# Head attention: each half step of a tile becomes score, max tile with its odd half first, score, half the values

## The chip, the cores and the metric

The kernel runs on one core of one Trainium2 chip. The metric is the device time of one execution in microseconds, lower is better.

## What is computed

Two transformer-like layers over `x` of 8 x 1024 x 128 in float32. Only the first layer's attention is touched by the change:

```python
EMBED_DIM = 128; NUM_HEADS = 16; HEAD_DIM = 8; BLOCK = 64
def body(carry, kv):                     # over blocks of 64 keys
    out, m, l = carry
    scores = einsum('bhqd,bhkd->bhqk', Q, K_blk) * SCALE
    m_new = maximum(m, scores.max(axis=-1))
    corr = exp(m - m_new)
    exp_scores = exp(scores - m_new)
    chunk_sum = exp_scores.sum(axis=-1)
    l_new = chunk_sum * corr + chunk_sum
    out_new = out * corr + einsum('bhqk,bhkd->bhqd', exp_scores, V_blk)
...
x = layernorm(x + attention(x)); x = layernorm(x + ffn(x))
x = layernorm(x + causal_attention(x)); x = layernorm(x + soft_moe(x))
```

## The kernel before

The first 1480 of some 2541 us are `head_attention`; the rest (`mlp_causal_experts`) is the same in both kernels.

The 16 heads are in four groups of four (`G = 4`). A batch has `UNITS = 8` units: a unit is one group and one half (512) of the queries. A unit has `NT = 8` tiles of 128 keys. The engines' programs are written out by hand, each in its own order, and meet through semaphores.

In a tile TensorE does three kinds of work:

- **Score** (`score_tile`, L487): for each of the four heads one matmul, 34 rows deep, 128 keys by 512 queries. Heads 0 and 2 lie in rows 0 to 33 (`e = 0`) of the operands, heads 1 and 3 in rows 64 to 97 (`e = 1`); two of the 34 extra rows subtract the row's maximum. ScalarE takes the exponential of each (L415) into `prob`.
- **Max tile** (`max_pair`, L477): twice in a tile, for a later unit, two matmuls of 512 columns, one for each `e`, into `max_ps[half]`. VectorE reduces each max tile: half 0 in L325, half 1 in L328. The first of its two matmuls waits for the reduction that empties its banks (`max_taken`), the second signals (`max_scored`).
- **Values** (`values`, L500): the previous tile's probabilities times `v_pad`, in two halves of four matmuls with 32 columns of weights each, side by side.

Each engine works through its queue in order. Scores go through a ring of three banks (`ring`). `TURNS` lists the turns of the ring in a unit: the 32 scores, and besides a turn after tile 1, 3 and 6 for a piece of the next batch's projections (`("p", i)`) and one after tile 4 for the transposition of the maxima (`("n", 0)`, L507). The projections come only in units 1, 2 and 5 of a batch; in the other units these turns go by unused, and the numbering of the banks goes on as if they had been used. A score waits for the exponential (`exp_done`) of the turn that last used its bank: three turns back, or more where an unused turn lies there.

After the last values of a unit (which stand in tile 0 of the next unit) VectorE copies the accumulator to `oT` (`copy_acc`, L345). It stands in VectorE's queue behind the second reduction of tile 0. The first values of the new unit, in tile 1, wait for this copy (`acc_copied`), since they overwrite the accumulator.

Once a unit VectorE also does `row_maxima` (L336, L338), and in unit 2 of a batch the inverse of the denominators (`den.invert`).

Of the kernel before, what the change touches and what calls it, by code (L numbers as in the profile page):

```python
# [37 lines left out]
def wait(eng, sem, value):  # L38

    if not (isinstance(value, int) and value <= 0):  # L40
        eng.wait_ge(sem, value)
# [14 lines left out]
def head_attention(nc, t, ident, X, scr, loads, pairs, mlp, den):  # L56
# [4 lines left out]
    with ExitStack() as ctx:  # L61
# [41 lines left out]
        def piece_of(b, u, i):  # L103
            v = u + 1 if b == 0 and u < 2 else (None if b == 0 and u == 2 else u)
            return {1: (0, 1, 2), 2: (None, 3, None), 5: (4, 5, None)}.get(v, (None,) * 3)[i]
# [323 lines left out]
        @block.tensor  # L429
        def _(pe):  # L430
            def wait_bank(turn, b, u, last):

                unit = b * UNITS + u
                k, back = TURNS.index(turn), 0
                while True:
                    k -= len(ring)
                    if k < 0:
                        k, back = k + len(TURNS), back + 1
                    kind, n = TURNS[k]
                    v = (u - back) % UNITS  # L440
                    if kind == "n" and last and u - back == UNITS - 1:
                        continue
                    if kind == "p" and (b - (u < back) < 0 or piece_of(b - (u < back), v, n) is None or (last and u >= back)):
                        continue
                    break
                if kind == "s":
                    wait(pe, exp_done, (unit - back) * (NT * G) + (n + 1))
                elif kind == "n":
                    wait(pe, max_copied, unit - back + 2)
                else:  # L450
                    pe.wait_ge(piece_copied, (b + (1 if u >= back else 0)) * PIECES + (piece_of(b - (u < back), v, n) + 1))

            def project(n, j, dst):

                c = j % 2
                if j == 0:
                    pe.wait_ge(x_loaded, n * 16 + 16)
                if j < 4:
                    for _ in range(4 if n == 1 and j == 0 else 1):
                        mm = pe.matmul(dst, w[j // 2][:, :], xt[:, c * CH:(c + 1) * CH], start=True, stop=True)  # L460
                else:
                    for i in range(QT):
                        mm = pe.matmul(dst[:, i * D:(i + 1) * D], xt[:, (c * QT + i) * P:(c * QT + i + 1) * P], w[2][:, :],
                                       start=True, stop=True)
                mm.then_inc(projected, 1)

            def max_pair(n, unit, u, s):

                g, part = u % UNITS // 2, u % 2
                pair, q, half = s // (2 * QT), s // 2 % QT, s % 2  # L470
                if s == 0 and part == 0:
                    pe.wait_ge(stack_loaded[g], n * 96 + 96)
                wait(pe, max_taken, unit * TILES + (s - 1))
                q0 = part * CH + q * P
                for e in range(2):
                    rows = head_rows(2 * pair + e)
                    mm = pe.matmul(max_ps[half][:, e * CH:(e + 1) * CH], q_st[g][rows, pair, q0:q0 + P],  # L477
                                   k_st[g][rows, pair, half * CH:(half + 1) * CH], start=True, stop=True)
                mm.then_inc(max_scored, 1)

            def score_tile(b, u, tile, h, last):

                g, part = u // 2, u % 2
                turn = ("s", tile * G + h)
                rows = head_rows(h)
                wait_bank(turn, b, u, last)
                pe.matmul(ring[bank_of(turn)][:, :], k_st[g][rows, h // 2, tile * P:(tile + 1) * P],  # L487
                          q_st[g][rows, h // 2, part * CH:(part + 1) * CH], start=True, stop=True).then_inc(scored, 1)

            def values(b, unit, u, tile, half):  # L490

                g = u % UNITS // 2
                cols = slice(half * (CH // 2), (half + 1) * (CH // 2))
                if tile == 0 and half == 0:
                    wait(pe, acc_copied, unit)
                    if u % 2 == 0:
                        pe.wait_ge(v_padded, b * NG + (g + 1))
                pe.wait_ge(exp_done, b * (UNITS * NT * G) + ((u * NT + tile) * G + G))
                for h in range(G):
                    mm = pe.matmul(acc[32 * h:32 * h + 32, cols], v_pad[g % 2][:, tile, h, :], prob[:, tile % 2, h, cols],  # L500
                                   start=(tile == 0 and half == 0), stop=(tile == NT - 1 and half == 1), skip_group_check=True)
                if half == 1:
                    mm.then_inc(pv_done, 1)

            def turn_max(unit):
                pe.wait_ge(max_split, unit * 2 + 2)
                pe.transpose(ring[bank_of(("n", 0))][0:TOPS + G * QT, 0:P], max_parts[:, :], ident[:, :]).then_inc(max_turned, 1)  # L507

            pe.wait_ge(w_loaded, 3 * 16)
            for j in range(4):  # L510
                project(0, j, max_ps[j // 2][:, j % 2 * CH:(j % 2 + 1) * CH])
            for j in range(4, PIECES):
                project(0, j, ring[j % 2][:, :])
            pe.wait_ge(piece_copied, PIECES)
            pe.wait_ge(ones_loaded, 8 * 16)
            for s in range(TILES):
                max_pair(0, 0, 0, s)
            for s in range(2):
                max_pair(0, 1, 1, s)
            turn_max(0)  # L520
            for s in range(2, LEAD):
                max_pair(0, 1, 1, s)

            def batch(b, first, last):
                for u in range(UNITS):
                    unit = b * UNITS + u
                    pe.wait_ge(max_placed, (unit + 1) * 64)
                    for tile in range(NT):
                        def ahead_max(h):
                            i = 2 * tile + h  # L530
                            ahead, s = 1 + (i + LEAD) // TILES, (i + LEAD) % TILES
                            if not (last and u + ahead >= UNITS):
                                max_pair(b + (u + ahead) // UNITS, unit + ahead, u + ahead, s)

                        def values_before(half):
                            if tile > 0:
                                values(b, unit, u, tile - 1, half)
                            elif not (first and u == 0):
                                values(b, unit - 1, u - 1, NT - 1, half)

                        ahead_max(0)
                        score_tile(b, u, tile, 0, last)
                        score_tile(b, u, tile, 1, last)
                        ahead_max(1)
                        values_before(0)
                        score_tile(b, u, tile, 2, last)
                        score_tile(b, u, tile, 3, last)
                        values_before(1)
                        if tile == 4 and not (last and u == UNITS - 1):
                            wait_bank(("n", 0), b, u, last)  # L550
                            turn_max(unit + 1)
                        if tile in PIECE_TILES and not last:
                            i = PIECE_TILES.index(tile)
                            if piece_of(b, u, i) is not None:
                                wait_bank(("p", i), b, u, last)
                                project(b + 1, piece_of(b, u, i), ring[bank_of(("p", i))][:, :])
                        if last and u == UNITS - 1 and tile == 1:
                            pe.wait_ge(loads[0][2], len(loads) * 16)
                            pe.wait_ge(max_taken, B * UNITS * TILES)
                            mlp.project(pe, 0)  # L560
                        if last and u == UNITS - 1 and tile == 5:
                            mlp.turn_x1(pe, 0, 0)

            each_batch(pe, batch)
            for half in range(2):
                values(B - 1, B * UNITS - 1, UNITS - 1, NT - 1, half)
# [1342 lines left out]
```

## Time and profile before

| | |
|---|---|
| median of 3 runs | 2543.13 us (2541.91 to 2544.19) |
| profiled execution, its own time | 2542.96 us |
| profiled execution, span | 2541.2 us |
| granted TensorE clock, mean | 0.982 |
| TensorE matmul busy | 2449.6 us (96%) |
| VectorE busy | 1761.8 us (69%) |
| ScalarE busy | 1694.4 us (67%) |

The span runs from the first to the last instruction of the profiled execution; its own time is that of the whole execution. Busy time counts an engine's instructions; a matmul that follows idle time is recorded from its weight load on. In the rows a score or max matmul is one record; two that run side by side in the two row groups are listed as x2 with the time that they cover together. The view of the order of time leaves an engine's idle time out unless it is given in brackets.

### The profile page before, as it was taken

What the parts mean: (1) busy time and instruction counts of PE and PEld (TensorE: products, weight loads), DVE (VectorE), ACT (ScalarE), POOL (GpSimd) and SP (SyncE); (2) the same over time, 40 slices, a digit from 0 to 9 for tenths busy, and PEclk for the clock granted to TensorE, in tenths of its full rate; (3) what the DMA queues carried; (4) which work ended last, traced back from release to release, by engine and by line L of the source; (5) the groups of instructions that cost most, each with busy time, mean ns of one, the idle gap of its engine ahead of it and who ended that gap; (6) DMA issues with size and microseconds to landing.
All of it is one profiled execution on the core that took longest, in us unless ns stands there. A gap on an engine that the chain in (4) does not pass through costs nothing. (4 is left out here: it accounts for less than half of the span.)

```text
span 2541.2 us, 43978 instructions
## 1 busy us (share of the span) xinstructions
PE 2449.6 (96%) x16846; PEld 1211.5 (48%) x16846; DVE 1761.8 (69%) x3005; ACT 1694.4 (67%) x3061; POOL 324.7 (13%) x513
## 2 busy tenths in 40 slices
PE   5999999999999999999999999999999999999986
PEld 2344344444443443443444435555656565665565
DVE  5889888888988898898899723444354544444465
ACT  1788888888888888888888844455555555555543
POOL 0100100101101101001000010111121221212121
PEclk6999999999999999999999999999999999999997
DMA  6222211301302211212110110000000000000000
GB/s 171 72 73 48 92 40 33 106 23 39 101 23 50 90 47 46 72 45 92 40 25 24 31 29 26 13 13 13 13 13 21 13 21 13 21 1 9 1 9 25
DMA packets 56976, 104.33 MB, mean 41 GB/s; under 512 B 8592, under 2 KB 33328, under 8 KB 54576
## 3 DMA queue, kind: packets, MB, share of 16 engines
q1 hardware_dynamic: 56768, 101.52, 13.9%
q8 instruction: 134, 2.20, 0.3%
q14 instruction: 74, 0.61, 0.1%
HBM read 56.90 MB, written 43.55 MB: 40 GB/s over the span
## 5 line engine op out<-in xcount | busy, mean ns | idle before, releaser
L415 ACT ACTIVATE prob<-pair 128x512 f32<-128x512 f32 x2048 | 1110.7, 595 | 254.0 <-PE pair L487 228.5
L325 DVE TENSOR_REDUCE blk_max<-pair 128x2 f32<-128x1024 f32 x512 | 626.4, 1223 | 155.9 <-PE pair L477 147.1
L500 PE MATMUL pair<-prob,v_pad 128*32 128x256 f32 x8192 | 655.0, 391 | 6.8 <-ACT prob L415 0.6
L328 DVE TENSOR_REDUCE blk_max<-pair 128x16 f32<-128x1024 f32 x512 | 621.8, 1215 | 0.0
L477 PE MATMUL pair<-k_stack,q_stack 34*128 34x512 f32 x2048 | 530.4, 463 | 23.7 <-DMA q_stack<-z_scr 12.3
L487 PE MATMUL pair<-q_stack,k_stack 34*128 34x512 f32 x2048 | 541.4, 455 | 0.3
L487 PEld LDWEIGHTS pair<-q_stack,k_stack 34*128 34x128 f32 x2048 | 251.2, 184 | 271.8 <-ACT prob L415 221.4
L477 PEld LDWEIGHTS pair<-k_stack,q_stack 34*128 34x128 f32 x2048 | 214.6, 186 | 243.2 <-issue 168.1
L500 PEld LDWEIGHTS pair<-prob,v_pad 128*32 128x32 f32 x8192 | 161.3, 108 | 309.9 <-issue 156.2
L1398 ACT ACTIVATE hid<-pair,w_g 128x512 f32<-128x512 f32 x128 | 87.3, 687 | 233.6 <-PE pair L1573 233.2
L1573 PE MATMUL pair<-hid,w_h 128*128 128x512 f32 x512 | 230.2, 593 | 0.7 <-ACT hid L1398 0.7
L1573 PE MATMUL pair<-gated,w_h 128*128 128x512 f32 x512 | 228.6, 593 | 0.0
L1573 PEld LDWEIGHTS pair<-gated,w_h 128*128 128x128 f32 x512 | 93.9, 190 | 101.4 <-issue 100.0
L1563 PE MATMUL pair<-x1T,w_w 128*128 128x512 f32 x256 | 124.1, 607 | 17.9 <-ACT silu L1389 14.5
L1573 PEld LDWEIGHTS pair<-hid,w_h 128*128 128x128 f32 x512 | 93.2, 190 | 96.2 <-issue 94.7
L1154 DVE TENSOR_TENSOR pair<-pair,mask 128x128 f32<-128x128 f32 x64 | 19.2, 300 | 170.9 <-PE pair L1611 170.8
L290 POOL TENSOR_TENSOR max_parts<-row_max,zeros 128x16 fp32r<-128x16 f32 x64 | 14.1, 221 | 962.6 <-DVE row_max L338 962.6
L1170 DVE SCALAR_TENSOR_TENSOR pre_d<-pair,row_inv,X 128x128 f32<-128x128 f32 x64 | 22.5, 351 | 129.9 <-PE pair L1647 128.7
L1098 DVE SCALAR_TENSOR_TENSOR gated<-pair,w_s,silu 128x512 f32<-128x512 f32 x64 | 47.7, 745 | 80.6 <-ACT silu L1389 61.2
L1424 ACT ACTIVATE pT<-pair 128x512 f32<-128x512 f32 (+2 forms) x96 | 43.4, 488 | 86.5 <-PE pair L1620 85.7
L1389 ACT ACTIVATE silu<-pair,w_s 128x512 f32<-128x512 f32 x64 | 44.0, 687 | 57.2 <-PE pair L1563 56.8
L1563 PEld LDWEIGHTS pair<-x1T,w_w 128*128 128x128 f32 x256 | 44.4, 191 | 67.8 <-issue 29.6
(188 smaller groups left out, 2318.4 us busy)
## 6 DMA issues: line engine op xcount, KB each, us to landing
q_stack<-q_scr SPq DMA_DIRECT2D x64, 256.0 KB
k_stack<-k_scr SPq DMA_DIRECT2D x64, 256.0 KB
q_scr<-X SPq DMA_DIRECT2D x7, 2048.0 KB, 6.9
k_scr<-X SPq DMA_DIRECT2D x14, 1024.0 KB, 10.3
X<-in_xT SPq DMA_DIRECT2D x8, 512.0 KB, 4.6
q_stack<-maxT SPq DMA_DIRECT2D x256, 4.0 KB
o_scr<-oT SPq DMA_DIRECT2D x256, 16.0 KB
inv<-r_scr SPq DMA_DIRECT2D x16, 256.0 KB, 3.3
```

The costliest lines, as they stand in the source:

```text
L325: dve.tensor_reduce(blk_max[:, u % 2, heads, q, 0], max_ps[half][:, :].rearrange("p (e k) -> p e k", e=2), AX_X, ALU.max).then_inc(max_tak ...
L328: dve.tensor_reduce(blk_max[:, u % 2, heads, q, 1:NBLK], max_ps[half][:, :].rearrange("p (e n k) -> p e n k", e=2, k=KBLK), AX_X, ALU.max) ...
L415: act.activation(prob[:, tile % 2, h, :], ring[bank_of(("s", tile * G + h))][:, :], ACT.Exp, scale=SCALE0).then_inc(exp_done, 1)
L477: mm = pe.matmul(max_ps[half][:, e * CH:(e + 1) * CH], q_st[g][rows, pair, q0:q0 + P], k_st[g][rows, pair, half * CH:(half + 1) * CH], sta ...
L487: pe.matmul(ring[bank_of(turn)][:, :], k_st[g][rows, h // 2, tile * P:(tile + 1) * P], q_st[g][rows, h // 2, part * CH:(part + 1) * CH], s ...
L500: mm = pe.matmul(acc[32 * h:32 * h + 32, cols], v_pad[g % 2][:, tile, h, :], prob[:, tile % 2, h, cols], start=(tile == 0 and half == 0), ...
L1098: dve.scalar_tensor_tensor(gated[:, n, :], banks.bank(name), scales["s2"][:, n:n + 1], silu[:, n % 2, :], ALU.mult, ALU.mult).then_inc(ban ...
L1389: act.activation(silu[:, n % 2, :], banks.bank(name), ACT.Silu, scale=scales["s1"][:, n:n + 1]).then_inc(banks.release(name), 1)
L1398: act.activation(dst[:, m, :], banks.bank(name), ACT.Gelu, scale=scale[:, m:m + 1]).then_inc(banks.release(name), 1)
L1424: act.activation(pT[i % 2][:, p * QT:p * QT + n, :].rearrange("p a b -> p (a b)"), banks.bank(name)[:, 0:n * P], ACT.Copy).then_inc(banks. ...
L1563: pe.matmul(banks.take(pe, name), w[:, n * P:(n + 1) * P], x1T[:, :], start=True, stop=True).then_inc(banks.full(name), 1)
L1573: mm = pe.matmul(bank, w[:, i, m * P:(m + 1) * P], src[:, i, :], start=(i == 0), stop=(i == MC - 1))
```

## The change

The order of TensorE's instructions within a tile. Before: max tile, two scores, max tile, half the values, two scores, half the values. After: twice the same half step of score (even head), max tile, score (odd head), half the values. Within a max tile the odd half (`e = 1`) is issued first.

```diff
@@ max_pair
                 q0 = part * CH + q * P
-                for e in range(2):
+                for e in (1, 0):
                     rows = head_rows(2 * pair + e)
@@ batch, in each tile
-                        ahead_max(0)
-                        score_tile(b, u, tile, 0, last)
-                        score_tile(b, u, tile, 1, last)
-                        ahead_max(1)
-                        values_before(0)
-                        score_tile(b, u, tile, 2, last)
-                        score_tile(b, u, tile, 3, last)
-                        values_before(1)
+                        for half in range(2):
+                            score_tile(b, u, tile, 2 * half, last)
+                            ahead_max(half)
+                            score_tile(b, u, tile, 2 * half + 1, last)
+                            values_before(half)
```

TensorE's program in tile 1 of a unit, before, with what each instruction waits for (L477 max tile, L487 score, L500 values):

```order
L477 MATMUL pair<-k_stack,q_stack 128x512 [waits max_taken]
L477 MATMUL pair<-k_stack,q_stack 128x512
L487 MATMUL pair<-q_stack,k_stack 128x512 [waits exp_done] x2
L477 MATMUL pair<-k_stack,q_stack 128x512 [waits max_taken]
L477 MATMUL pair<-k_stack,q_stack 128x512
L500 MATMUL pair<-prob,v_pad 32x256 [waits exp_done,v_padded,acc_copied]
L500 MATMUL pair<-prob,v_pad 32x256 x3
L487 MATMUL pair<-q_stack,k_stack 128x512 [waits exp_done] x2
L500 MATMUL pair<-prob,v_pad 32x256 [waits exp_done]
L500 MATMUL pair<-prob,v_pad 32x256 x3
```

The same tile of TensorE's program after the change:

```order
L487 MATMUL pair<-q_stack,k_stack 128x512 [waits exp_done]
L477 MATMUL pair<-k_stack,q_stack 128x512 [waits max_taken]
L477 MATMUL pair<-k_stack,q_stack 128x512
L487 MATMUL pair<-q_stack,k_stack 128x512 [waits exp_done]
L500 MATMUL pair<-prob,v_pad 32x256 [waits exp_done,v_padded,acc_copied]
L500 MATMUL pair<-prob,v_pad 32x256 x3
L487 MATMUL pair<-q_stack,k_stack 128x512 [waits exp_done]
L477 MATMUL pair<-k_stack,q_stack 128x512 [waits max_taken]
L477 MATMUL pair<-k_stack,q_stack 128x512
L487 MATMUL pair<-q_stack,k_stack 128x512 [waits exp_done]
L500 MATMUL pair<-prob,v_pad 32x256 [waits exp_done]
L500 MATMUL pair<-prob,v_pad 32x256 x3
```

The second max tile has moved from before the first values to behind them, between the scores of heads 2 and 3; the score of head 1 stands directly before the values that wait for the copy. The programs of the other engines keep their order.

## Rows read from the trace of the kernel before

**Rows 1.** Busy time by stretch, one unit (us; counts in brackets; PEclk granted clock).

```profile
862.48:884.11 21.63, 21.53 (x197) 8.83 (x194) 19.64 (x20) 17.51 (x34) 1.32 (x4) 1.00 0.03 6
```

**Rows 2.** VectorE's copies: all of L345, then single ones (start us, us, engine, line).

```profile
L345 DVE COPY oT<-pair x64: 681/681/691, 86.5 to 1477.0; 128x512 f32<-128x512 f32 x64
...
862.83 0.68 DVE L345 COPY oT<-pair 128x512 f32<-128x512 f32 x1
...
884.46 0.68 DVE L345 COPY oT<-pair 128x512 f32<-128x512 f32 x1
...
907.41 0.68 DVE L345 COPY oT<-pair 128x512 f32<-128x512 f32 x1
...
972.42 0.68 DVE L345 COPY oT<-pair 128x512 f32<-128x512 f32 x1
...
995.97 0.68 DVE L345 COPY oT<-pair 128x512 f32<-128x512 f32 x1
...
1018.97 0.68 DVE L345 COPY oT<-pair 128x512 f32<-128x512 f32 x1
```

**Rows 3.** Order of time, TensorE, tile 0 and parts of tile 1.

```profile
860.01 0.50 PE L477 MATMUL pair<-k_stack,q_stack 34*128 34x512 f32 x2
860.35 0.40 PE L487 MATMUL pair<-q_stack,k_stack 34*128 34x512 f32 x2
860.58 0.40 PE L477 MATMUL pair<-k_stack,q_stack 34*128 34x512 f32 x2
860.91 0.64 PE L500 MATMUL pair<-prob,v_pad 128*32 128x256 f32 x8
861.48 0.50 PE L487 MATMUL pair<-q_stack,k_stack 34*128 34x512 f32 x2
...
862.48 0.50 PE L477 MATMUL pair<-k_stack,q_stack 34*128 34x512 f32 x2
...
863.56 0.64 PE L500 MATMUL pair<-prob,v_pad 128*32 128x256 f32 x8
864.13 0.49 PE L487 MATMUL pair<-q_stack,k_stack 34*128 34x512 f32 x2
```

**Rows 4.** Order of time, VectorE and ScalarE, the same two tiles.

```profile
860.55 1.23 DVE L325 TENSOR_REDUCE blk_max<-pair 128x2 f32<-128x1024 f32 x1 [0.54 <-PE pair L477]
861.69 1.22 DVE L328 TENSOR_REDUCE blk_max<-pair 128x16 f32<-128x1024 f32 x1
...
860.83 2.27 ACT L415 ACTIVATE prob<-pair 128x512 f32<-128x512 f32 x4 [0.20 <-PE pair L487]
...
864.66 1.09 ACT L415 ACTIVATE prob<-pair 128x512 f32<-128x512 f32 x2 [0.27 <-PE pair L487]
```

**Rows 5.** Order of time, tile 2 (PEld: weight load).

```profile
865.12 0.50 PE L477 MATMUL pair<-k_stack,q_stack 34*128 34x512 f32 x2
...
865.46 0.83 PE L487 MATMUL pair<-q_stack,k_stack 34*128 34x512 f32 x2
...
865.79 0.18 PEld L487 LDWEIGHTS pair<-q_stack,k_stack 34*128 34x128 f32 x1 [0.30 <-ACT prob L415]
...
865.82 0.70 PE L477 MATMUL pair<-k_stack,q_stack 34*128 34x512 f32 x2
...
866.46 0.64 PE L500 MATMUL pair<-prob,v_pad 128*32 128x256 f32 x8
```

**Rows 6.** Order of time, TensorE, transposition and tile 5.

```profile
873.38 0.29 PE L507 MATMUL pair<-ident,max_parts 128*48 128x128 f32 x1
873.60 0.51 PE L477 MATMUL pair<-k_stack,q_stack 34*128 34x512 f32 x2
...
874.71 0.64 PE L500 MATMUL pair<-prob,v_pad 128*32 128x256 f32 x8
```

**Rows 7.** Order of time, TensorE, tile 3 of unit 2 of a batch.

```profile
823.75 0.40 PE L487 MATMUL pair<-q_stack,k_stack 34*128 34x512 f32 x2
...
824.60 0.50 PE L477 MATMUL pair<-k_stack,q_stack 34*128 34x512 f32 x2 [0.45 <-DVE blk_max L328]
```

## Prediction

> **What bounds the kernel now.** I first read the busy time of one unit (862.48 to 884.11 us) [rows 1]. TensorE is busy 21.53 of 21.63 us at a granted clock of 1.00 (its 2.4 GHz level), VectorE 19.64, ScalarE 17.51. TensorE sets the pace. Its busy time also hides waits, though, because a matmul's record begins at its weight load, so I went on to the order of time.
>
> The length of a unit is the step between two copies of L345 [rows 2]. A unit without projections takes 21.63 us (862.83 to 884.46). With projections it is 22.95 (unit 5 of a batch), 23.55 (unit 1) and 23.00 (unit 2). There are 64 copies, the first at 86.5 and the last at 1477.0: 1390.5 us in 63 steps. Forty of them are plain, seven are a unit 5, six a unit 1 and six a unit 2: 865 + 161 + 141 + 138 = 1305, and four special steps at the two ends share the other 85.
>
> One tile without any wait [rows 3] runs from 860.01 to 862.48 and takes 2.47 us: max pair 0.34 to the score pair, 0.23 to the next max pair, 0.33 to the values, 0.57 to the second score pair (861.48), then 0.43 for that pair alone and 0.57 for the other values. The first pair of a run of pairs pays 0.10 for its weight load: 0.34 against 0.23. The last pays 0.33 until the values start. Four heads' values take 0.57.
>
> Eight such tiles are 19.76 us and the transposition after tile 4 takes 0.22 (873.38 to 873.60 [rows 6]). The remaining 1.65 us of a unit are waits, and they have two causes.
>
> (a) Tile 1: its first values start 1.08 us after the tile (862.48 to 863.56) instead of 0.90. They wait for the copy, 862.83 + 0.68 = 863.51 [rows 2, 3]. Wait: 0.18.
>
> (b) Where the bank turn of a projection goes by unused (after tiles 1, 3, 6), the next tile's score of head 1 takes the bank of the previous tile's head 3. Tile 2 begins at 865.12, but the second score's weights are loaded only at 865.79, when the exponential of 864.66 (two in 1.09) has ended at 865.75; the values start at 866.46, 1.34 after the tile begins [rows 5]. Wait: 0.43, three times a unit. The max pair behind the blocked score is held up with it. After the transposition (tile 5) the same wait is 0.21 (873.60 to 874.71 is 1.11, not 0.90) [rows 6].
>
> Sum: 0.18 + 3 x 0.43 + 0.21 = 1.68, against 1.65 found.
>
> **The change, worked out.** No instruction is added or removed. Three pairs, then one, become two and two. Rows 0 to 33 and 64 to 97 still alternate, so a score shares its time with the opposite half of a max tile. That such a pair overlaps is in the trace: the blocked score loads at 865.79 while a max matmul's record starts at 865.82, and both max matmuls and the score are through when the values start 0.67 later (0.10 + 0.23 + 0.33) [rows 5].
>
> Streams: the new half is 0.10 + 0.23 + 0.33 = 0.66, then 0.57 of values. A tile is 2 x 1.23 = 2.46, against 2.47. That is 0.01 a tile, 0.05 a unit.
>
> Exponentials. ScalarE starts head 0's exponential 0.48 after its score streams (860.35 to 860.83), head 2's 0.53 after that record starts (864.13 to 864.66, of it 0.10 weight load), and the second of two 0.49 later (1.09 for two of 0.60) [rows 3, 4]. Before: head 2's score starts at 1.47 in the tile, its exponential at 2.00, head 3's at 2.49, done at 3.09. That is 0.62 in the next tile; the load follows 0.05 later and streams at 0.77, where 0.33 was wanted: 0.44, as found. After: head 2's score starts at 1.23, the exponentials at 1.76 and 2.25, done at 2.84 = 0.38 in the next tile; 0.43 for the load, 0.53 for the stream against the same 0.33. Wait: 0.20. Each of the three waits falls by 0.22 or 0.23. After the transposition the 0.22 it takes covers the 0.20, so 0.21 falls to nothing. Gain: 3 x 0.22 + 0.21 = 0.87.
>
> The copy. VectorE starts a reduction 0.54 after a first max pair's record (860.01 to 860.55), and the next two operations 1.14 and 1.13 later (861.69, 862.83) [rows 2 to 4]. Before: reductions at 0.54 and 1.68, copy at 2.81, done at 3.49, values at 3.55, wanted at 2.47 + 0.90 = 3.37: 0.18. After: the second max tile's last matmul streams at 1.23 + 0.33 = 1.56, its reduction starts 0.44 later at 2.00, the copy at 3.13, done at 3.81, values at 3.87. But the values now come earlier in the tile: 2.46 + 0.66 = 3.12. Wait: 0.75. Loss: 0.57.
>
> Plain unit: -0.05 - 0.87 + 0.57 = -0.35, so 21.28. Forty times: -14.0.
>
> Unit 1 of a batch projects in tiles 1, 3 and 6, so its turns are used and only the wait after the transposition is saved: -0.05 - 0.21 + 0.57 = +0.31; six times +1.9. Unit 5 projects in tiles 1 and 3 and keeps tile 7's gain: +0.08; seven times +0.6. Unit 2 projects in tile 3: -0.05 - 0.21 - 2 x 0.22 + 0.57 = -0.13. In it the denominators' inverse also makes VectorE late: the second max pair comes at 824.60, 0.85 after the score instead of 0.23 [rows 7], a wait of 0.62. The pair is now wanted 0.66 later in the tile (1.23 for 0.57) and its reduction ends 0.32 later (2.00 for 1.68), so 0.34 of the wait goes: -0.47 in all; six times -2.8. The special steps and the time ahead of the first copy: about -1.4, an estimate from the same terms (-0.7 for the last batch's unit 2, which has no projection and saves 0.34 of the inverse's wait besides; -0.35 for unit 0 and -0.35 for the rest together, where max tiles run out).
>
> Sum: -14.0 + 1.9 + 0.6 - 2.8 - 1.4 = -15.7 us. The profiled execution took 2542.96 us by its own time (span 2541.2), the median is 2543.13; both give 2527.3 to 2527.4.
>
> Bounds: what the trace does not show is a pair of a score with the first-issued half of a max tile at the start of a run, and its handover to VectorE. If the two started 0.05 apart, a half would take 0.05 more: the 1000 halves with a max tile (1024 less the 24 ahead of the loop) would give +50, but the pair of 865.79 and 865.82 lost at most 0.01 (0.67 for 0.66) [rows 5]; 0.01 would be +10. I take 0. A handover to VectorE 0.05 later adds 0.05 to the copy's wait, +3; 0.05 earlier -3.
>
> One rule is to be weighed here. The reduction now waits for a max matmul that ends beside a score, and both signal. The last reduction's start after such a pair is taken as 0.44, as after a pair with one signal [rows 3, 4]. The Trainium skill, "TensorE: Matmul & The Clock Gate", section "The cost: per-tile semaphore tail", says that signals of matmuls that run together are written one after the other, about 26 ns each. By it the copy's wait would be 0.026 longer, an estimate of +1.6 us in 62 units: 2529. The trace has no row for it, and the sum goes by 0.44.
>
> **The rivals.**
> *The copy's lateness is not made up* (slower, 0.07). VectorE works 19.64 of what would be 21.28 us, and its idle time now lies in small pieces, one ahead of each reduction. The copy (3.13 to 3.81 after tile 0 begins) pushes the next reduction from 2.46 + 0.77 = 3.23 to 3.81 at the latest. Against it: that reduction ends at 5.04, and since tile 1 is 0.75 longer, its banks are wanted only at 2.46 + 3.21 = 5.67. It decides when TensorE waits a further 0.35 in a unit; if tiles 2 and 3 each paid 0.4, a unit would be 0.45 longer than before: 62 x 0.45 = +28, 2571.
>
> *The scores' lead is lost* (no measurable change, 0.08). If two of the four cuts (0.22 each) fail, because ScalarE's second exponential of a tile is late, -0.35 becomes +0.09, or about -15.7 + 62 x 0.22 = -2: 2541. For it: nothing but that ScalarE is 81% busy; against it, head 0's exponential starts at 0.58, head 1's at 1.07, and ScalarE can take the next at 1.56, before 1.76.
>
> *A score and a max matmul of another line do not overlap* (slower, 0.02). Then each half has a third stream: 1000 x 0.23 = +230, about 2760. [Rows 5] speak against it.
>
> *The copy's wait does not grow* (faster still, 0.03): if VectorE took the copy ahead as before, 0.57 of loss is gone: 62 x 0.57 = 35, 2492.
>
> **How the numbers follow.** The forecast has 0.80. Its own range is 2522 to 2537, the bounds above: -3 for an earlier handover and a little for the special steps, +10 for 0.01 in each half. Measurement tells a change from none beyond 0.2%, some 5 us. Faster: 0.80 + 0.03 and a part of the second rival, 0.84. Same: 0.07. Slower: 0.09. The range that should hold it 8 times in 10 also takes in part of the way to no change: 2520 to 2539.
>
> **What would show it.** In the profile of the changed kernel a plain unit has copies 21.3 us apart; tile 1 takes 3.2 us, tiles 2, 4 and 7 2.67 (tile 4 without the transposition), tile 5 2.46. Unit 1 of a batch is longer than before, 23.85. Wrong would be: half steps in which the values start over 0.68 after the score outside the tiles with waits, waits of max matmuls for reductions outside unit 2, or an unchanged 0.43 after an unused turn.

## The result and the profile after

The changed kernel takes 2528.74 us (median of 6, 2526.84 to 2532.16) against 2542.99 us (median of 6): ratio 0.9943, 95% interval 0.9933 to 0.9953, so 14 us or 0.6% less. The profiled execution took 2529.64 us by its own time, span 2527.9. Below, an execution in which the granted clock was at its lower level for a long stretch is named and left out of the medians and ratios.

One plain unit by its stretch (same columns as [rows 1]):

```profile
855.38:876.67 21.29, 20.61 (x195) 8.02 (x193) 20.41 (x20) 17.58 (x34) 0.89 (x4) 1.00 0.03 7
```

TensorE's busy time went from 21.53 to 20.61 us while the unit lost only 0.34. The work is the same, but 0.68 us of its waiting is now visible as idle time: the wait for the copy, ahead of the values at 856.12 below, has become longer than the records before it. The shorter waits before lay under records that overlap. VectorE's busy time rises by 0.77 with the same work, because the records of its reductions no longer overlap. The clock is 1.00 as before.

VectorE's copies, the answer to [rows 2]:

```profile
L345 DVE COPY oT<-pair x64: 678/680/692, 86.9 to 1462.6; 128x512 f32<-128x512 f32 x64
```

From the first to the last copy it is 1375.7 us against 1390.5. Step by step over the 63 (the difference of each kind's steps, from the copies of both traces): 40 plain units -0.34 each (21.63 to 21.30), six units 1 +0.28 (23.55 to 23.84), seven units 5 +0.11 (22.95 to 23.07), six units 2 -0.42 (22.97 to 22.55), four special ones together -1.13. Sum: -14.8. Of the whole, 0.4 us is lost again ahead of the first copy and 1.1 behind the last one, so the spans differ by 13.3 us. Behind the last copy both kernels have the same program. In the fourteen profiles of this case what follows the last copy took 1061.9 to 1065.6 us, without relation to the kernels' order, so I take the 1.1 for spread.

TensorE in order of time, tiles 0 to 2 of a plain unit, the answer to [rows 3, 5]. A max tile's two records are listed as x2 although a score stands between them in time:

```profile
852.24 0.49 PE L487 MATMUL pair<-q_stack,k_stack 34*128 34x512 f32 x1
852.24 0.73 PE L477 MATMUL pair<-k_stack,q_stack 34*128 34x512 f32 x2
852.58 0.39 PE L487 MATMUL pair<-q_stack,k_stack 34*128 34x512 f32 x1
852.90 0.64 PE L500 MATMUL pair<-prob,v_pad 128*32 128x256 f32 x8
853.47 0.50 PE L487 MATMUL pair<-q_stack,k_stack 34*128 34x512 f32 x1
...
854.71 0.49 PE L487 MATMUL pair<-q_stack,k_stack 34*128 34x512 f32 x1
...
856.12 0.64 PE L500 MATMUL pair<-prob,v_pad 128*32 128x256 f32 x8 [0.68 <-DVE oT L345]
...
857.92 0.49 PE L487 MATMUL pair<-q_stack,k_stack 34*128 34x512 f32 x1
...
858.36 0.50 PE L487 MATMUL pair<-q_stack,k_stack 34*128 34x512 f32 x1
858.79 0.64 PE L500 MATMUL pair<-prob,v_pad 128*32 128x256 f32 x8
859.36 0.50 PE L487 MATMUL pair<-q_stack,k_stack 34*128 34x512 f32 x1
```

A half step without a wait takes 0.66 us to the values (852.24 to 852.90) and 1.23 in all; a score and the opposite max matmul start together. Tile 1: 854.71 to 856.12 is 1.41, a wait of 0.75 for the copy, before 0.18. Tile 2, after an unused turn: 857.92 to 858.79 is 0.87, a wait of 0.21, before 0.44. Now the tile after the transposition, the answer to [rows 6]:

```profile
865.71 0.29 PE L507 MATMUL pair<-ident,max_parts 128*48 128x128 f32 x1
865.93 0.49 PE L487 MATMUL pair<-q_stack,k_stack 34*128 34x512 f32 x1
...
866.60 0.64 PE L500 MATMUL pair<-prob,v_pad 128*32 128x256 f32 x8
```

0.67 us to the values: no wait, before 0.21. VectorE and ScalarE in the same tiles 0 and 1, the answer to [rows 4]:

```profile
853.01 1.23 DVE L325 TENSOR_REDUCE blk_max<-pair 128x2 f32<-128x1024 f32 x1
854.24 1.23 DVE L328 TENSOR_REDUCE blk_max<-pair 128x16 f32<-128x1024 f32 x1
855.38 0.68 DVE L345 COPY oT<-pair 128x512 f32<-128x512 f32 x1
855.98 1.22 DVE L325 TENSOR_REDUCE blk_max<-pair 128x2 f32<-128x1024 f32 x1
857.45 1.23 DVE L328 TENSOR_REDUCE blk_max<-pair 128x16 f32<-128x1024 f32 x1 [0.26 <-PE pair L477]
...
852.83 2.26 ACT L415 ACTIVATE prob<-pair 128x512 f32<-128x512 f32 x4 [0.21 <-PE pair L487]
```

The second reduction starts 2.00 after the tile (854.24 - 852.24) instead of 1.68, the copy at 3.14 and ends at 3.82; the values follow 0.06 later. The next second reduction (857.45) already waits for TensorE again: VectorE has made up its lateness within the tile. Unit 2 of a batch, tile 3, the answer to [rows 7]:

```profile
817.96 0.49 PE L487 MATMUL pair<-q_stack,k_stack 34*128 34x512 f32 x1
818.37 0.51 PE L477 MATMUL pair<-k_stack,q_stack 34*128 34x512 f32 x2
818.71 0.39 PE L487 MATMUL pair<-q_stack,k_stack 34*128 34x512 f32 x1
819.03 0.64 PE L500 MATMUL pair<-prob,v_pad 128*32 128x256 f32 x8
```

It takes 1.07 us to the values instead of 0.66, a wait of 0.41. The same tile before:

```profile
823.41 0.50 PE L477 MATMUL pair<-k_stack,q_stack 34*128 34x512 f32 x2
...
825.02 0.64 PE L500 MATMUL pair<-prob,v_pad 128*32 128x256 f32 x8
```

There it took 1.61 us instead of 0.90, a wait of 0.71. Of this wait for VectorE behind the inverse 0.30 is gone.

### The profile page after: what moved, and what is told of

It reads as the page before. It is cut to its first block and busy times, and to the rows that moved or that the text cites. A ratio compares the mean times of both kernels' runs of the same rounds, so it can differ in the third digit from the quotient of the medians.

```text
span 2527.9 us, 43977 instructions
## 1 busy us (share of the span) xinstructions
PE 2403.5 (95%) x16846; PEld 1161.7 (46%) x16846; DVE 1807.7 (72%) x3005; ACT 1696.1 (67%) x3061; POOL 324.6 (13%) x513
## 5 line engine op out<-in xcount | busy, mean ns | idle before, releaser
L487 PE MATMUL pair<-q_stack,k_stack 34*128 34x512 f32 x2048 | 780.2, 453 | 0.2
L477 PE MATMUL pair<-k_stack,q_stack 34*128 34x512 f32 x2048 | 742.8, 453 | 20.4 <-DMA q_stack<-z_scr 12.7
L500 PE MATMUL pair<-prob,v_pad 128*32 128x256 f32 x8192 | 655.0, 391 | 43.0 <-DVE oT L345 42.4
L487 PEld LDWEIGHTS pair<-q_stack,k_stack 34*128 34x128 f32 x2048 | 320.0, 185 | 430.9 <-ACT prob L415 322.8
L500 PEld LDWEIGHTS pair<-prob,v_pad 128*32 128x32 f32 x8192 | 161.3, 108 | 395.1 <-ACT prob L415 228.6
L477 PEld LDWEIGHTS pair<-k_stack,q_stack 34*128 34x128 f32 x2048 | 296.9, 187 | 34.7 <-issue 12.9
L290 POOL TENSOR_TENSOR max_parts<-row_max,zeros 128x16 fp32r<-128x16 f32 x64 | 14.2, 222 | 976.5 <-DVE row_max L338 976.5
```

## The experiments

The theory: the change shortens the waits of head 1's score at unused turns of the ring (and after the transposition), and pays with a longer wait for the copy; the streams themselves cost the same. The rivals: spreading the scores and max tiles evenly is itself the gain; or the order of the two halves of a max tile is.

### One edit at a time

The changed kernel with the even half of a max tile first again:

```diff
-                for e in (1, 0):
+                for e in range(2):
```

> The changed kernel with the even half of each max tile first again, so that a half step is even score, even max, odd max, odd score. My theory: two matmuls of the same row group stand one behind the other at both ends of the half step, so it has three streams instead of two. Each half step is 0.23 us longer, 1000 of them: about +150 to +230 us against before, since part of it covers the waits; 2690 to 2775. A plain unit takes 23.9 us or more. Rival: the row groups play no part and the gain is only in where the scores stand: then the time is that of the changed kernel, 2529.

Measured: 2529.03 us, ratio to before 0.9945 (0.993 to 0.996), the changed kernel's time; a plain unit takes 21.32 us. My theory failed here. The trace shows how: weight loads (PEld) and matmuls of one half step, then VectorE's next reduction.

```profile
849.67 0.18 PEld L487 LDWEIGHTS pair<-q_stack,k_stack 34*128 34x128 f32 x1 [0.41 <-ACT prob L415]
849.67 0.50 PE L487 MATMUL pair<-q_stack,k_stack 34*128 34x512 f32 x1
849.68 0.29 PEld L477 LDWEIGHTS pair<-k_stack,q_stack 34*128 34x128 f32 x2
849.68 0.72 PE L477 MATMUL pair<-k_stack,q_stack 34*128 34x512 f32 x2
...
850.45 1.23 DVE L325 TENSOR_REDUCE blk_max<-pair 128x2 f32<-128x1024 f32 x1
```

A max matmul starts 0.01 us after the even score. By the program the next in line is the even max matmul, which needs the score's row group. In the single records it is the odd one (the one that signals VectorE) that runs from 849.68, and the even one from 850.01: TensorE let the later instruction pass. The signal does not pass: by the trace's record of the semaphore it came at 850.43, after the even matmul's record ends (850.41), not at 850.18 when the odd one's ends. The reduction starts at 850.45.

The other piece alone, the old order with the odd half first:

```diff
-                for e in range(2):
+                for e in (1, 0):
```

> The kernel before with only the odd half of each max tile first. My theory: nothing is gained by it, a max tile's two matmuls run side by side in either order; a pair of odd and even is followed by a pair of even and odd, each row group has one matmul in each pair. A plain unit stays 21.63 us, the time 2543 within 5 us. Rival: the order of issue alone is worth a part of the 14 us, or costs 0.1 a pair at each seam (1000 seams of max and score: up to +100 us).

Measured: 2543.37 us, ratio 1.0009 (0.9997 to 1.002); plain units 21.61 us. Worth nothing by itself either.

Only the first half step in the new order:

```diff
                         score_tile(b, u, tile, 0, last)
                         ahead_max(0)
                         score_tile(b, u, tile, 1, last)
                         values_before(0)
                         score_tile(b, u, tile, 2, last)
-                        ahead_max(1)
                         score_tile(b, u, tile, 3, last)
+                        ahead_max(1)
                         values_before(1)
```

> Only the first half step has the new order (score, max tile odd first, score, values); in the second the two scores come first and the max tile behind them. My theory: the gain at unused turns needs only that head 1's score is the last ahead of the values and that the second max tile is out of the first half step; heads 2 and 3 start as early as in the changed kernel, the second reduction starts at the same place: within 5 us of the changed kernel, 2524 to 2534. Rival: both half steps must be alike: half of the gain or less, 2536 or more.

Measured: 2530.57 us, ratio 0.9953 (0.9938 to 0.9968), plain units 21.31. The alternation in the second half is not needed. What is left of the change is that the second max tile is out of the first half step and head 1's score at its end; these two were not tested apart.

### The unused turns

The ring counts only the turns that are used; a score waits for the third real turn back:

```diff
+        USED = []
+        for b_ in range(B):
+            for u_ in range(UNITS):
+                for turn_ in TURNS:
...
+                    if turn_[0] == "p" and (end or piece_of(b_, u_, turn_[1]) is None):
+                        continue
+                    USED.append((b_, u_, turn_))
+        PLACE = {t_: i_ for i_, t_ in enumerate(USED)}
-        def bank_of(turn):
-            return TURNS.index(turn) % len(ring)
+        def bank_of(turn, b=0, u=0):
+            return PLACE[b, u, turn] % len(ring)
```

with the old order:

> The order of before, but a bank turn that no projection uses is left out of the ring, so a score always takes the bank of three real turns back. My theory: the three waits of 0.43 us a plain unit go, and 0.2 to 0.3 of it comes back at the copy: a plain unit takes 20.4 to 20.7 us, units 2 and 5 lose about 0.4, unit 1 stays. 40 x 1.0 + 13 x 0.4: about -45 to -52, 2491 to 2498. Rival: the waits are ScalarE's limit and only move: no change, 2543.

and with the new:

> The changed order with the same continuous ring. My theory: the change gains only at unused turns and loses at the copy, so with the turns gone the loss is left: it is not faster than the kernel of before with this ring, about 0 to 8 us slower, 2493 to 2502; unit 1 keeps its +0.3. Rival: spreading scores and max tiles evenly is itself what helps ScalarE and VectorE: then it is some 14 us faster than the old order with this ring, 2480.

Measured: 2493.78 us (ratio 0.9806, 0.9791 to 0.982) and 2497.2 us (0.9821, 0.9804 to 0.9837). The ring alone is worth 49 us in the old order, and with it the new order is 3.4 us behind: the slowest execution of the one took 2495.0, the fastest of the other 2496.95. A plain unit takes 20.61 and 20.70 us, unit 1 (whose turns were always used) 23.55 and 23.83. The gain of 14 us that the rival asked for does not show. But the new order still pays its longer wait for the copy here, so this pair alone does not settle whether the spread of work is a gain of its own; the two kernels with the inverse moved, below, do.

### The copy

The accumulator's copy as an activation on ScalarE behind the exponentials of tile 0:

```diff
-                dve.tensor_copy(oT[:, :], acc[:, :]).then_inc(acc_copied, 1)
+                act.activation(oT[:, :], acc[:, :], ACT.Copy).then_inc(acc_copied, 1)
...
+                        if tile == 0 and not (first and u == 0):
+                            copy_acc(unit - 1)
```

> The order of before with the accumulator's copy moved from VectorE to ScalarE, behind the four exponentials of tile 0. My theory: the old order waits only 0.18 us for the copy, and the copy's 0.5 to 0.6 on ScalarE delays the next exponential about as much as is saved: within 8 us of before, 2538 to 2551. Rival: VectorE's load is what bounds the old order (19.64 of 21.63 us): then a plain unit loses up to 0.6 us, 64 x 0.6 = 38, 2505.

> The changed order with the copy on ScalarE. My theory: in the changed order the first values of tile 1 wait 0.75 us for the copy, because it stands behind the reduction of the max tile that moved to the end of the tile; without it most of the 0.75 goes: a plain unit takes 20.8 to 20.9 us instead of 21.29, every other kind falls by as much, 62 x 0.46 = 28: about 2500. Rival: the wait of the values is for something else, or the 0.75 comes back on ScalarE: 2529.

> The changed order with both: continuous ring and the copy on ScalarE. My theory: the two waits are separate, both go: a plain unit takes 20.2 us, near eight tiles of 2.46 and the transposition (19.9), 40 x 1.1 + 22 x 0.6 = 57 to 62 below the changed kernel: about 2468. Rival: with both gone VectorE (19.2 us of work in a unit) or ScalarE takes over and only the larger of the two gains is left: 2495.

Measured: 2550.95 us in the old order (ratio 1.0032, 1.002 to 1.0043), 2502.12 in the new (0.9837, 0.9822 to 0.9851), 2468.2 with both edits in the new (0.9709, 0.9692 to 0.9725). A plain unit takes 21.72, 20.81 and 20.22 us. So the copy's wait is what the new order pays: moving the copy away from VectorE is worth 27 us there and costs 8 in the old. Moving it also takes 0.68 us of work a unit off VectorE, but the trace shows the gain at the wait itself: from the second values of tile 0 to the first of tile 1 the new order took 1.98 us and now takes 1.50, where 1.23 would be no wait; the old order goes from 1.65 to 1.73, where 1.47 would be none. With the copy on ScalarE the new order is 49 us faster than the old (2502 against 2551), with three unused turns in both. The two waits are separate: 31.5 us for the ring and 26.6 for the copy make 58, and both together give 60.5.

The last combination, the old order with both:

> The order of before with continuous ring and the copy on ScalarE, the last of the eight combinations. My theory: the change loses only at the copy; with the copy elsewhere and the unused turns gone it should be worth something again, since the old order asks for its second max tile 0.66 us earlier in the tile while the reductions are as long, and once the other waits are gone VectorE is what it waits for. Expected here 2485 to 2492 against 2468.2 for the changed order. Rival: the change has no worth beyond the unused turns: then both are within 4 us, 2464 to 2472.

Its four executions took 2605.5 to 2789.1 us, and their times say nothing of the order: the granted clock was at the lower of its levels for long stretches (below). In the stretches at full clock the plain units take 20.47 us, unit 2 22.65; the changed order has 20.22 and 21.87.

### The inverse, and the clock

The inverse of the denominators goes to the end of tile 3 of unit 2, in the old and the new order with the continuous ring and the copy on ScalarE:

```diff
-                        if u == 2 and i == 4 and not first:
+                        if u == 2 and i == 7 and not first:
                             den.invert(dve, b - 1)
```

> The old order with continuous ring and the copy on ScalarE, with the denominators' inverse (1.2 us on VectorE, unit 2 of a batch) moved from tile 2 to the end of tile 3, where VectorE idles 1.1 us while TensorE projects. In the run without this move TensorE stood still for 0.88 us at the second max tile in unit 2, six times, and after two of the six its granted clock was at the lower level (1.2 GHz) for 282 and 152 us. Theory: the standing time comes before the fall and is its occasion; without it the clock stays at 1.00 in the whole head stage, and the time is that of the units at full clock: 40 units of 20.47 against 20.22 in the changed order, unit 2 some 0.7 us shorter than its 22.67: 2480 to 2490. Rival: the fall comes from something else in this kernel; the clock falls again and the time is over 2550 in at least one run.

> The same move of the inverse in the changed order with continuous ring and the copy on ScalarE. The changed order waits less at this place (its second max tile stands 0.66 us later in the tile), so the move is worth 0.2 to 0.4 us in six units, about 2 us: 2465 to 2468. If the inverse delays the reductions of tile 4 instead, nothing: 2468.

Measured: 2483.85 us in the old order (ratio 0.9768, 0.9752 to 0.9783) and 2464.88 us in the new (0.9694, 0.9679 to 0.9709), three executions each; unit 2 takes 21.58 and 21.25 us. The fourth took 2546 and 2537 us, at a mean clock of 0.952 and 0.947. The second kernel is the fastest of all: 3.1% below the kernel before, 2.5% below the changed one, but only 3 us below the one without the move, whose four executions all kept their clock.

So the new order is worth 19 us here, although no turn is unused and the copy is not on VectorE. The place is the tile after the transposition, first in the old, then in the new order (L510 transposition, L480 max, L490 score, L503 values):

```profile
840.19 0.29 PE L510 MATMUL pair<-ident,max_parts 128*48 128x128 f32 x1
840.41 0.50 PE L480 MATMUL pair<-k_stack,q_stack 34*128 34x512 f32 x2
...
840.86 0.18 PEld L490 LDWEIGHTS pair<-q_stack,k_stack 34*128 34x128 f32 x1 [0.15 <-ACT prob L424]
...
841.51 0.64 PE L503 MATMUL pair<-prob,v_pad 128*32 128x256 f32 x8
```

```profile
828.42 0.29 PE L510 MATMUL pair<-ident,max_parts 128*48 128x128 f32 x1
828.64 0.50 PE L490 MATMUL pair<-q_stack,k_stack 34*128 34x512 f32 x1
...
829.30 0.64 PE L503 MATMUL pair<-prob,v_pad 128*32 128x256 f32 x8
```

From the transposition to the values the old order takes 1.32 us, where 0.22 + 0.90 = 1.12 would be no wait; the new one takes 0.88 = 0.22 + 0.66. The wait of 0.20 for an exponential is gone. It makes 0.21 of the 0.28 by which a plain unit is shorter (20.48 to 20.20); the waits for the copy are 0.26 and 0.27. So the spread of work is no gain of its own, and the rival falls: with the other two waits out of the way, what the new order is worth is mostly this third one.

### How far a matmul passes

The changed kernel with max tiles taken apart, in each half step even score, even max, odd score, odd max:

```diff
-                            ahead_max(half)
+                            ahead_max(half, (0,))
                             score_tile(b, u, tile, 2 * half + 1, last)
+                            ahead_max(half, (1,))
```

> The changed kernel with each half step written as even score, even max, odd score, odd max. In the run with the even half first, the trace showed the odd max matmul side by side with the even score, ahead of the even max matmul that stands before it in the program and shares the score's row group. Theory A: TensorE starts a matmul whose row group is free ahead of an earlier one that only waits for its row group, but never ahead of one that waits for a semaphore. Then the odd score runs beside the even score, a half step without waits stays 0.66 us, and after an unused turn the blocked odd score holds the odd max matmul back, 0.23 us three times a plain unit: 2540 to 2560. Theory B: only the two matmuls of one max tile change places (their weights and sizes are alike), else the order of the program holds. Then each half step is 0.89 us: 1000 x 0.23 less what covers waits, 2680 to 2760.

Measured: 2579.66 us, ratio 1.0143 (1.0126 to 1.0159), 20 us above theory A's range and 100 below B's. A half step without a wait, and one after an unused turn (L489 score, L478 max, L502 values):

```profile
851.70 0.50 PE L489 MATMUL pair<-q_stack,k_stack 34*128 34x512 f32 x2
852.04 0.40 PE L478 MATMUL pair<-k_stack,q_stack 34*128 34x512 f32 x2
852.36 0.64 PE L502 MATMUL pair<-prob,v_pad 128*32 128x256 f32 x8
...
855.40 0.49 PE L489 MATMUL pair<-q_stack,k_stack 34*128 34x512 f32 x1
855.74 0.39 PE L478 MATMUL pair<-k_stack,q_stack 34*128 34x512 f32 x1
855.84 0.50 PE L489 MATMUL pair<-q_stack,k_stack 34*128 34x512 f32 x1
856.17 0.39 PE L478 MATMUL pair<-k_stack,q_stack 34*128 34x512 f32 x1
```

Both scores start together although the even max matmul stands between them: 0.66 us to the values, so theory A holds for the free half step. Where the odd score waits for its exponential, the odd max matmul behind it does not pass it: four streams one by one, and the values at 856.50 by the next tile, 1.10 after the first. In the changed kernel the same half step took 0.87, so such a place costs 0.23. I had counted three in a plain unit; the tile after the transposition is a fourth (0.21), and the four are 0.89 of the 0.96 by which a plain unit is longer (22.26 us against 21.30). Another 0.04 is at the wait for the copy.

## Why the prediction was right

**Forecast 2527.3, measured 2528.74.** -15.7 us were forecast, -14.2 measured, by the steps that the prediction gave:

- *The gain at unused turns*, 0.44 to 0.20 each: measured 0.21, so 0.23 each. After the transposition 0.21 to nothing: measured 0.67 for 0.66. That this is where the gain comes from is shown by the continuous ring, with which the change is no longer faster.
- *The loss at the copy*, 0.18 to 0.75: measured 0.75. That it is the copy is shown by the two kernels with the copy on ScalarE, -27 us in the new order and +8 in the old.
- *The streams*: a tile of 2.46. Measured 2.47 (852.24 to 854.71), so the 0.05 a unit did not come. The three turns gave 0.23 where 0.22 was taken, which makes up for most of it: a plain unit takes 21.30 instead of 21.28.
- *Unit 1* +0.31, measured +0.28; *unit 5* +0.08, measured +0.11.
- *Unit 2* -0.47, measured -0.42. The wait behind the inverse was 0.71 and not 0.62, since the late pair also pays for its weight load (825.02 - 824.60 is 0.42, not 0.33); of it 0.34 was to go and 0.30 went.
- *The special steps* -1.4: of it -1.05 was for the four between the copies, measured -1.13. The -0.35 for unit 0 did not come; the first copy stands 0.4 us later, with a range of 84.9 to 87.8 over all the kernels, so no run shows this term.
- *Signals of neighbouring matmuls.* The second reduction starts at 2.00 in the tile, 0.43 after its matmul streams beside a score (853.81 to 854.24), where 0.44 was taken from pairs with one signal. The two signals do come one after the other: by the trace's record of the semaphores the max matmul's at 854.22 and the score's 0.034 later, and so in 802 of the 804 such pairs from 100 to 1400 us. But the max matmul stands ahead of the score in the program and its signal is first, so the reduction does not wait for the other. The Trainium skill, "TensorE: Matmul & The Clock Gate", section "The cost: per-tile semaphore tail", says that such signals are written one after the other, about 26 ns each; the trace agrees that they follow one another, and has 34 ns. The estimate of 2529 that the prediction gives by that rule puts the delay on the wrong one of the two; that the measured time lies close to it is chance. Where the score stands ahead of the last max matmul (even score, even max, odd score, odd max, above) the max matmul's signal is the second, and the wait for the copy is 0.04 longer.

What the prediction had wrong in its reasons: it took the alternation of the row groups in the program for the reason why the pairs form, and so did I in the first expectation. The odd half first is worth nothing: with the even half first the time is the same within the intervals. *The lateness after the copy* was rejected as a rival because TensorE is late itself, and the row of 857.45 shows it.

## What to carry to other kernels

Write down when each wait's releaser is ready and when it is wanted, within one period, before and after a reordering: with the steps from the trace this gave the three kinds of wait in a plain unit (unused turn, transposition, copy) to 0.02 us. A matmul that waits for a semaphore holds back the ones behind it, at 0.23 us a place here, so what waits longest should stand last ahead of the next independent block. And once such a table stands, ask for each wait whether it need be there at all: leaving out unused turns of the bank ring was worth three times the reordering, and the reordering's own worth was 14 us in the original kernel, 49 with the copy on ScalarE, -3 with the continuous ring and 19 with both and the inverse moved.

## What the runs showed of the hardware

**TensorE lets a matmul pass an earlier one that waits only for its row group.** The odd max matmul and, further, a score of another line passed an even max matmul; the signals came in program order (850.43 for a matmul recorded to 850.18). The length of the half step bears the records out: 0.66 us, where strict order would need a third stream of 0.23. A matmul that waits for a semaphore was not passed: 1.10 us for a half step of 0.66, and in [rows 5] the max tile behind the blocked score, whose first matmul uses the other row group, starts only at 865.82, behind the score's load at 865.79 (0.23 after the even score, as in a free tile, would be 865.69). The Trainium skill, "TensorE: Matmul & The Clock Gate", section "The mechanism", says that matmuls start and end strictly in program order. The traces of these two runs differ from that in the starts, by 0.33 us in the first; the signals agree with it. The measurement decides.

**The granted clock fell in the middle of steady work.** The old order with continuous ring and the copy on ScalarE, in the profiled execution:

```profile
700.00:790.00 90.00, 89.30 (x830) 37.22 (x826) 81.65 (x77) 77.89 (x148) 8.08 (x16) 1.00 0.20 49
810.00:1080.00 270.00, 270.00 (x1463) 96.44 (x1461) 143.10 (x134) 138.63 (x259) 11.21 (x27) 0.50 0.13 38
```

The clock was at 2.4 GHz for over 700 us and then at 1.2 GHz for 294, in which a plain unit took 34.9 us instead of 20.47; from 1431.7 us on it was there for another 164. (The expectation for the moved inverse has 282 and 152; the trace's clock has 294 and 164.) TensorE's longest pause ahead of the first:

```profile
797.28 0.40 PE L490 MATMUL pair<-q_stack,k_stack 34*128 34x512 f32 x2
798.57 0.49 PE L480 MATMUL pair<-k_stack,q_stack 34*128 34x512 f32 x2 [0.88 <-DVE blk_max L340]
```

The lower level is recorded from 800.2. Six such pauses of 0.88 us stand in the trace and the clock fell after two. Moving the inverse took these pauses away, and three of that kernel's four executions kept the clock, where none of the four had before. In the changed order with the same move the profiled one of four had a fall, for 188 us from 1291.2, after this:

```profile
1289.01 0.51 PE L480 MATMUL pair<-k_stack,q_stack 34*128 34x512 f32 x2 [0.52 <-DVE blk_max L337]
```

The continuous ring in the old order had seven pauses of 0.60 to 0.68 us and no fall, and the changed kernel has one of 0.68 in nearly every unit and no fall. So a fall followed a pause in each of the three cases seen, but most pauses, longer ones among them, are followed by none. What decides stays open; that the pauses are the cause is not shown. In the profiled executions it was seen only in kernels with both edits. A kernel that is faster by 3% here can lose 3% in one execution of four; the changed kernel showed nothing of it in its six. Of the ten executions of the old order with the odd half first, three took 2550 to 2555 us at a mean clock of 0.976 to 0.979 instead of 0.982 to 0.984; no profile shows where.
